# Linear attention of a decoder: the complement branch from the plain branch and a constant position matrix

## The edit

The features of one minus q and one minus k have the product of the plain ones plus six times the cosine of the angle between the two positions, so a constant 256 by 256 matrix (`distance`) times the values is added to the plain numerator, and its row sums (`distance_sum`) to the plain denominator. The complement rows, their turned queries, key sums, blocks and products are gone; ScalarE also writes the values unscaled (`v1`), and `distances` multiplies them. The product and the distances have a bank each by the parity of the batch. The last batch has its outputs in two halves, its two transposes apart, and the projection is in three parts, each with a bank. The order on all three engines is new, and two constants (256 KB and 2 KB) are loaded. `KV, QT, NUM, DIST` are 2, 3, 4, 6 after, and the waits on `at1_kv` and `at1_qTe` count one for a batch.

```diff
         den = big[:, 7752:7816].rearrange("p (t a h) -> p t a h", t=TPB, a=2)
-        KV, QT, OUT = 2, 4, 6
-        AT = 2 * (D + H)
+        den_sum = big[:, 7816:7848].rearrange("p (t h) -> p t h", t=TPB)
...
             def turned_values(b):
 
                 if b >= 2:
-                    act.wait_ge(s("at1_kv"), 2 * (b - 1))
+                    act.wait_ge(s("at1_kv"), b - 1)
+                    act.wait_ge(s("at1_dist"), b - 1)
                 act.wait_ge(s("at1_v"), b + 1)
                 for t in range(TPB):
                     for z in range(2):
-                        last = act.activation(rv[:, b % 2, t, z * D:z * D + D], ps[:, 1, t * D:t * D + D], ACT.Copy,
-                                              scale=sincos[:, t, z:z + 1])
-                last.then_inc(s("at1_rv"), 1)
+                        act.activation(rv[:, b % 2, t, z * D:z * D + D], ps[:, 1, t * D:t * D + D], ACT.Copy,
+                                       scale=sincos[:, t, z:z + 1])
+                act.activation(v1[:, b % 2, :, :], ps[:, 1, 0:TPB * D].rearrange("p (t c) -> p t c", t=TPB), ACT.Copy
+                               ).then_inc(s("at1_rv"), 1)
...
-            def complements(b):
-                act.wait_ge(s("at1_nrm"), b + 1)
-                if b >= 2:
-                    act.wait_ge(s("at1_kv"), 2 * (b - 1))
-                act.activation(qk1c[:, b % 2, :, :], qk1[:, b % 2, :, :], ACT.Copy, scale=-1.0, bias=1.0
-                               ).then_inc(s("at1_cmp"), 1)
...
+            def last_result(t, bank):
+                act.wait_ge(s("at1_aT"), B + t)
+                act.activation(attT.rearrange("p (t l b) -> p b t l", t=TPB, b=B)[:, B - 1, t, :],
+                               ps[:, bank, TPB * D:TPB * D + P], ACT.Copy).then_inc(s("at1_aTe"), 1)
...
 
                 if b >= 1:
                     dve.wait_ge(s("at1_out"), b)
-                for a in range(2):
-                    dve.wait_ge(s("at1_kv"), 2 * b + a + 1)
-                    halves = bd[:, a, :].rearrange("p (z c) -> p z c", z=2)
-                    v.tensor_tensor(halves[:, :, 0:D], ps[:, KV + a, 0:2 * D].rearrange("p (z c) -> p z c", z=2),
-                                    diag[:, :].unsqueeze(1).broadcast_to([P, 2, D]), ALU.mult)
-                    last = v.tensor_tensor(halves[:, :, D:D + H],
-                                           ps[:, KV + a, 2 * D:2 * D + 2].unsqueeze(2).broadcast_to([P, 2, H]),
-                                           diag_h[:, :].unsqueeze(1).broadcast_to([P, 2, H]), ALU.mult)
-                last.then_inc(s("at1_bd"), 1)
-
-            def outputs(b):
+                dve.wait_ge(s("at1_kv"), b + 1)
+                halves = bd[:, :].rearrange("p (z c) -> p z c", z=2)
+                v.tensor_tensor(halves[:, :, 0:D], ps[:, KV, 0:2 * D].rearrange("p (z c) -> p z c", z=2),
+                                diag[:, :].unsqueeze(1).broadcast_to([P, 2, D]), ALU.mult)
+                v.tensor_tensor(halves[:, :, D:D + H],
+                                ps[:, KV, 2 * D:2 * D + 2].unsqueeze(2).broadcast_to([P, 2, H]),
+                                diag_h[:, :].unsqueeze(1).broadcast_to([P, 2, H]), ALU.mult).then_inc(s("at1_bd"), 1)
+
+            def outputs(b, a=0, z=TPB):
+                n = z - a
                 dve.wait_ge(s("at1_out"), b + 1)
+                dve.wait_ge(s("at1_dist"), b + 1)
                 if b >= 2:
                     dve.wait_ge(s("at1_aT"), b - 1)
-                both = ps[:, OUT:OUT + TPB, 0:AT].rearrange("p t (a c) -> p t a c", a=2)
-                own.step(v.tensor_scalar(den[:, :, :, :], both[:, :, :, D:D + H], Z_EPS, None, ALU.max))
-                own.step(v.reciprocal(den[:, :, :, :], den[:, :, :, :]))
-                for t in range(TPB):
-                    own.mark(v.tensor_tensor(att2[:, t, :, :].rearrange("p a (h d) -> p a h d", d=DH),
-                                             both[:, t, :, 0:D].rearrange("p a (h d) -> p a h d", d=DH),
-                                             den[:, t, :, :].unsqueeze(3).broadcast_to([P, 2, H, DH]), ALU.mult))
-                own.wait()
-                v.tensor_tensor(att[:, b % 2, :, :], att2[:, :, 0, :], att2[:, :, 1, :], ALU.add).then_inc(s("at1_att"), 1)
-
+                plain = ps[:, NUM + b % 2, 0:TPB * (D + H)].rearrange("p (t c) -> p t c", t=TPB)[:, a:z, :]
+                far = ps[:, DIST + b % 2, 0:TPB * D].rearrange("p (t c) -> p t c", t=TPB)[:, a:z, :]
+                sides = den[:, a:z, :, :]
+                both = den_sum[:, a:z, :]
+                per_head = lambda rows: rows.rearrange("p t (h d) -> p t h d", d=DH)
+                spread = lambda rows: rows.unsqueeze(3).broadcast_to([P, n, H, DH])
+                own.step(v.tensor_tensor(sides, plain[:, :, D:D + H].unsqueeze(2).broadcast_to([P, n, 2, H]),
+                                         distance_sum[:, a:z, :].unsqueeze(3).broadcast_to([P, n, 2, H]), ALU.add))
+                own.step(v.tensor_scalar(sides, sides, Z_EPS, None, ALU.max))
+                own.step(v.reciprocal(sides, sides))
+                own.mark(v.tensor_tensor(both, sides[:, :, 0, :], sides[:, :, 1, :], ALU.add))
+                own.mark(v.tensor_tensor(per_head(apart[:, a:z, :]), per_head(far), spread(sides[:, :, 1, :]), ALU.mult))
+                own.wait(1)
+                own.step(v.tensor_tensor(per_head(shared[:, a:z, :]), per_head(plain[:, :, 0:D]), spread(both), ALU.mult))
+                v.tensor_tensor(att[:, b % 2, a:z, :], shared[:, a:z, :], apart[:, a:z, :], ALU.add
+                                ).then_inc(s("at1_att"), 1)
+
+            k1_rest(0)
             project(0)
+            k1_rest(1)
+            normalise(0)
+            project(1)
             ln_normalise("at1", 1)
-            k1_rest(0)
-            normalise(0)
-            k1_rest(1)
-            project(1)
             normalise(1)
             blocks(0)
             project(2)
@@ -1139,13 +1146,14 @@
             blocks(2)
             outputs(2)
             blocks(3)
-            outputs(3)
+            outputs(3, 0, 1)
+            outputs(3, 1, 2)
             dve.wait_ge(s("at1_bo"), B)
             def projected_sum(part):
                 a, z = ln_tiles("xa1", part)
-                dve.wait_ge(s("at1_wo"), a // 4 + 1)
+                dve.wait_ge(s("at1_wo"), part + 1)
                 xb = x[:, a:z, :]
-                own.mark(v.tensor_tensor(xb, xb, ps[:, KV + a // 4, a % 4 * D:(a % 4 + z - a) * D]
+                own.mark(v.tensor_tensor(xb, xb, ps[:, WO_BANKS[part], 0:(z - a) * D]
                                          .rearrange("p (n d) -> p n d", d=D), ALU.add))
                 ln_stats("xa1", part)
...
@@ -1569,7 +1577,6 @@
                     pe.wait_ge(s("ff0_pd"), NT - 1)
                 else:
                     pe.wait_ge(s("at1_sub"), b)
-                    pe.wait_ge(s("at1_rv"), b)
                 pe.wait_ge(s("ln_xnT"), ln("at1", 2) + TPB * b // 4 + 1)
                 pe.matmul(ps[:, 0, :].rearrange("p (t c) -> p t c", t=TPB), first_row[:, :],
                           bqkv1[:, 0:2, :].rearrange("p a d -> p (a d)").unsqueeze(1).broadcast_to([P, TPB, 2 * D]),
@@ -1579,6 +1586,8 @@
                     last = pe.matmul(ps[:, 0, t * 2 * D:(t + 1) * 2 * D], xnT[:, n * P:n * P + P], wqkv1[:, 0:2, :],
                                      start=False, stop=(t == TPB - 1))
                 last.then_inc(s("at1_qk"), 1)
+                if b >= 1:
+                    pe.wait_ge(s("at1_rv"), b)
                 pe.matmul(ps[:, 1, 0:TPB * D].rearrange("p (t c) -> p t c", t=TPB), first_row[:, :],
                           bqkv1[:, 2, :].unsqueeze(1).broadcast_to([P, TPB, D]), start=True, stop=False)
...
-            def keys_values(b, a):
+            def keys_values(b):
                 if b >= 1:
                     pe.wait_ge(s("at1_bd"), b)
-                rows = (qk1, qk1c)[a]
                 for t in range(TPB):
-                    last = pe.matmul(ps[:, KV + a, 0:2 * D + 2], rows[:, b % 2, t, D:2 * D], rv[:, b % 2, t, :],
+                    last = pe.matmul(ps[:, KV, 0:2 * D + 2], qk1[:, b % 2, t, D:2 * D], rv[:, b % 2, t, :],
                                      start=(t == 0), stop=(t == TPB - 1))
                 last.then_inc(s("at1_kv"), 1)
 
             def plain_side(b):
                 pe.wait_ge(s("at1_nrm"), b + 1)
-                turned_queries(b, 0)
+                turned_queries(b)
                 pe.wait_ge(s("at1_rv"), b + 1)
-                keys_values(b, 0)
-
-            def complement_side(b):
-                pe.wait_ge(s("at1_cmp"), b + 1)
-                turned_queries(b, 1)
-                keys_values(b, 1)
+                keys_values(b)
+
+            def distances(b):
+
+                pe.wait_ge(s("at1_rv"), b + 1)
+                if b < 2:
+                    pe.wait_ge(s("ctx_lo"), b + 1)
+                else:
+                    pe.wait_ge(s("at1_aTe"), b - 1)
```

(173 more changed lines are left out.)

## What the kernel has to compute

```python
q = softmax(to_heads(query @ Wq + bq)); k = softmax(to_heads(query @ Wk + bk))   # over the 8 of a head
v = to_heads(query @ Wv + bv)
comp_q = 1.0 - q; comp_k = 1.0 - k
idx = pi / 2 * arange(1, m + 1) / m          # m = 256; feat gives 16 features
feat = lambda x: concatenate([x * sin(idx), x * cos(idx)], axis=-1)
def branch(qf_, kf_):
    kv = einsum('bhld,bhlm->bhdm', kf_, v)
    z = 1.0 / maximum(einsum('bhld,bhd->bhl', qf_, kf_.sum(axis=2)), 1e-6)
    return einsum('bhld,bhdm,bhl->bhlm', qf_, kv, z)
attn = branch(feat(q), feat(k)) + branch(feat(comp_q), feat(comp_k))
out = attn.transpose(2, 0, 1, 3).reshape(tgt_len, bsz, embed_dim) @ Wo + bo
```

## Baseline

| | |
|---|---|
| time, median of 3 | 496.08 us |
| span of the profiled execution | 492.0 us |
| PE / weight loads busy | 436.6 us (89%) / 337.5 us (69%) |
| DVE busy | 342.3 us (70%) |
| ACT busy | 308.7 us (63%) |
| POOL busy | 135.5 us (28%) |
| linear attention, first maximum to first sum of the projection | 153.10 to 196.40 us |

### Profiler output for the unedited kernel

The page is one execution under the profiler, slowest core; times in us unless marked ns, Lnnn a source line. Parts: engine busy times, 40 slices in busy tenths (PEclk is TensorE's granted clock), DMA queues, the critical chain, the costliest instruction groups (busy, mean ns, idle before and its releaser), DMA issues.

```text
span 492.0 us, 8264 instructions
## 1 busy us (share of the span) xinstructions
PE 436.6 (89%) x2662; PEld 337.5 (69%) x2662; DVE 342.3 (70%) x977; ACT 308.7 (63%) x605; POOL 135.5 (28%) x207
## 2 busy tenths in 40 slices
PE   1999899978998986689888888999999999999994
PEld 0567677756735875467776656787878787878783
DVE  3476867767699664676876867776768686858563
ACT  1477686632384441346655677778787878787881
POOL 7292300222111100535555412222222222121222
PEclk9999999999998998679999999999999999999998
DMA  8213551000220000011111020102020202020201
GB/s 297 78 31 112 155 144 46 12 1 1 89 84 1 1 1 0 8 25 35 25 33 31 1 87 1 83 5 86 2 86 1 87 0 86 0 86 2 87 0 43
DMA packets 14054, 24.03 MB, mean 49 GB/s; under 512 B 4001, under 2 KB 10785, under 8 KB 12609
## 3 DMA queue, kind: packets, MB, share of 16 engines
q1 hardware_dynamic: 13584, 22.71, 14.1%
q10 hardware_dynamic: 432, 0.85, 0.5%
HBM read 19.29 MB, written 0.59 MB: 40 GB/s over the span
## 4 chain that ended last, share of the span: by engine, by line
PE 36%; issue 8%; DVE 7%; POOL 3%; ACT 2%; POOLq 0%; DVEq 0%
PE ps L1705 5%; PE ps L1707 4%; PE ps L1706 4%; PE ps L1743 4%; PE ps L1742 4%; PE ps L1741 4%; DVE masked L924 2%; POOL xnT L502 2%; PE ps L1408 2%; PE ps L1365 2%; PE ps L1375 1%; PE ps L1682 1%; DVE odif L959 1%; ACT bigr L775 1%; PE ps L1420 1%
## 5 line engine op out<-in xcount | busy, mean ns | idle before, releaser
L1199 DVE TENSOR_TENSOR bigr<-ps,bigr 128x512 fp32r<-128x512 f32 x128 | 86.0, 688 | 51.6 <-ACT ps L776 51.6
L775 ACT ACTIVATE bigr<-ps,b 128x512 fp32r<-128x512 f32 x128 | 89.9, 703 | 32.3 <-PE ps L1707 32.3
L627 ACT ACTIVATE big<-ps 128x512 f32<-128x512 f32 (+1 forms) x128 | 68.9, 549 | 48.0 <-PE ps L1375 46.5
L776 ACT ACTIVATE ps<-ps,b 128x512 f32<-128x512 f32 x128 | 86.8, 678 | 0.0
L502 POOL TENSOR_TENSOR xnT<-xnT,big 128x512 f32<-128x512 f32 x32 | 41.4, 1293 | 148.6 <-DVE big L1207 148.6
L1365 PE MATMUL ps<-bigr,qk 128*128 128x256 f32 (+1 forms) x256 | 62.5, 330 | 6.9 <-DVE nmax L931 2.8
L1705 PE MATMUL ps<-k1hi,w1hi 128*128 128x512 f32 x128 | 52.8, 412 | 2.7 <-DVE bigr L1199 2.3
L931 DVE TENSOR_REDUCE nmax<-ps 128x2 f32<-128x512 f32 x64 | 42.6, 687 | 17.4 <-PE ps L1365 16.8
L1365 PEld LDWEIGHTS ps<-bigr,qk 128*128 128x128 f32 x256 | 40.4, 196 | 20.3 <-issue 11.9
L1741 PE MATMUL ps<-bigr,w2hi 128*128 128x512 f32 x128 | 51.0, 398 | 0.0
L1707 PE MATMUL ps<-k1lo,w1hi 128*128 128x512 f32 x128 | 50.6, 396 | 0.0
(11 more groups left out here) (194 smaller groups left out, 785.0 us busy)
## 6 DMA issues: line engine op xcount, KB each, us to landing
big<-gates SPq DMA_DIRECT2D x8, 1024.0 KB, 4.4
bigr<-qk SPq DMA_DIRECT2D x112, 32.0 KB, 1.9
wi<-in_wi SPq DMA_DIRECT2D x4, 512.0 KB, 4.4
wo<-in_wo SPq DMA_DIRECT2D x4, 512.0 KB, 4.6
big<-in_sel SPq DMA_DIRECT2D x1, 1024.0 KB, 8.7
wo<-in_w SPq DMA_DIRECT2D x1, 1024.0 KB, 4.8
wi<-in_w SPq DMA_DIRECT2D x1, 1024.0 KB, 7.4
x<-in_x SPq DMA_DIRECT2D x1, 512.0 KB, 4.8
```

The costliest lines, as they stand in the source:

```text
L627: act.activation(prob[:, h % 8, c], ps[:, 2 + h % 2, c], ACT.Exp, scale=DH ** -0.5).then_inc(s(L + "_exp"), 1)
L775: act.activation(ghi[:, u % 2, c, :], ps[:, c, :], ACT.Gelu_apprx_tanh, bias=b1[:, u % E1, c:c + 1])
L776: act.activation(ps[:, c, :], ps[:, c, :], ACT.Gelu_apprx_tanh, bias=b1[:, u % E1, c:c + 1]).then_inc(s("ff1_gel"), 1)
L1199: v.tensor_tensor(glo[:, u % 2, c, :], ps[:, c, :], ghi[:, u % 2, c, :].bitcast(f32), ALU.subtract).then_inc(s("ff1_glo"), 1)
```

## On the chip

Run time went down by 1.6%.

The changed kernel takes 486.88 us (median of 5, 486.39 to 488.68), the one before 495.81 us (494.04 to 496.13) beside it: ratio 0.9839, 95% interval 0.9814 to 0.9863, so 8.9 us by the medians and 6.8 to 9.2 by the interval. The profiled executions differ by less: their spans are 492.0 and 486.9 us. The mean granted clock of the profiled execution after is 0.963; the other four have 0.970 to 0.974.

A forecast was written before the change was run, and what follows sets the result against it. TensorE was taken to pace the linear attention batches, with VectorE next. Rows 2 to 4 us earlier plus about 4.5 us off the tail gave 6.5 to 8.5 us, less a little for the clock: 489.0 us, range 485.5 to 493.5.

The forecast's parts named there:

- TensorE paced the batches: Linear attention: TensorE sets the pace at 8.24 us a batch; the change takes about 1.9 us off.
- ahead of the last normalised rows: Linear attention batches: the last rows should be normalised 2 to 4 us earlier.
- the halved product: TensorE, each batch: half of the 2.12 us attention product goes away.
- the distances: TensorE, each batch: eight added passes of distance times values, estimated at 0.9 us.
- the outputs on VectorE: VectorE, each batch: outputs take 2.4 us, including one more step.
- the next limit: Linear attention: VectorE then bounds a batch at 6.3 us, or 6.8 with hand-overs.
- The step that failed: Split of the gain: 2 to 4 us ahead of the last normalised rows, about 4.5 us in the tail.
- the tail: Last normalised rows to first projection sum: halved product, missing complement side and parts take about 4.5 us off 15.2.
- the clock: Granted clock, already 0.73 from 194 to 200: a little taken off, as TensorE with more gaps may lose it sooner.
- The rival, the clock falling inside the batches: Four batches: granted clock falls to half, passes take twice as long, about 499 us; chance of slower 0.06.

## Review

### Why the prediction was right in its time and wrong in where the time is won

The forecast was 489.0 us (485.5 to 493.5); the kernel took 486.88 us, against 495.81 before.

**Main cause: TensorE paced the batches, and it has about 1.9 us less to do in each.** This was forecast and holds. The attention products of two batches start 8.24 us apart before and 6.21 after. With almost exactly this much TensorE work put back (turned queries and attention product done twice, 1.93 us a batch) and all else as changed they are 8.05 apart, and the kernel takes 491.31 us: 4.4 of the 8.9 us by the medians are gone again, 3.8 of 8.0 by the ratios. From the second batch's normalised rows to the fourth's 17.57 us pass before, 14.29 after and 17.22 with the work put back, so this work is worth 3.3 us ahead of the last normalised rows, inside the 2 to 4 that were forecast there. The prices held: the halved product took 1.15 us (2.12 before), the distances 1.05, the outputs on VectorE 2.4 (165.15 to 167.54), and the step of 6.21 is near the 6.3 that was forecast for VectorE as the next limit.

**The step that failed: where the gain lies.** Forecast were 2 to 4 us ahead of the last normalised rows and 4.5 in the tail, the stretch from there to the first sum of the projection. The two profiled executions show 5.3 ahead (180.56 to 175.22) and 0.8 in the tail (15.84 to 15.07 us). The two misses have opposite signs, and that the time came out inside the range is in part luck:

- *Left out of the sum: the new order at the start.* The forecast counted work only. Exponentials ahead of the scaled values and the layer norm's second half moved back bring the second batch's normalised rows from 9.89 to 7.68 us behind the first maximum, the 2.2 us that the sum ahead of the tail lacks. Undone in the changed kernel, this costs 2.1 us by the medians (489.01) and 0.9 by the ratios, with intervals that overlap. On the kernel before, the stretch from the first maximum to the first sum did not become shorter by it in the profile (43.29 and 43.30 us): TensorE, with all its passes, had used up the lead by the third batch's normalised rows. The time of that kernel was 1.5 us less by the ratio all the same, and where this comes from is open.
- *Not seen: a new wait.* The third batch's distances go to the bank from which ScalarE still has to evict the first batch's transposes, and ScalarE does the fourth batch's values first. TensorE stands 2.29 us. With this eviction moved ahead the wait is 0.99 us, the third product comes 6.22 us behind the second and not 7.21, and the kernel takes 485.45 us, 1.4 less. TensorE waits here for an eviction that reads other columns of the bank than those it writes. This is the guard that the Trainium skill, PSUM — Partial Sum Buffer, section "PSUM bank collisions raise a hardware error", asks for, by bank and not by address; the trace agrees that it is kept.
- *Not priced: the clock behind the wait.* The forecast took off only a little for the clock. In the profiled execution the granted clock falls right behind the wait, to 0.54 and 0.61, and the third product comes 1.7 us later than in an execution where nearly the same wait (2.30 us) left it at 1.00. This execution is the slowest of the five, by 1.5 us and more; whether the others had the fall is not known, as only the trace of this one is at hand.
- *Oversized: the rest of the tail.* With the shorter wait and the clock at 1.00 behind it the tail took 12.42 us, 3.4 less than before and not 4.5. So of the 3.7 us that are missing in the profile about 1.7 are the low clock, 1.0 the wait and 1.1 the size. Of the terms in it only the parts were measured by themselves: outputs and projection in parts shorten the stretch from the last product to the first sum from 7.32 to 5.42 us in the changed kernel and from 7.68 to 5.67 in the kernel before. Whole again they cost 1.2 us (488.12, an interval that overlaps); alone on the kernel before they bring 1.9 us (493.70 beside 495.56). The clock has a share here too: the first eight projection passes took 2.07 us in the changed kernel, with the clock at 0.50 from 188 on, and 1.16 at 1.00 in the kernel with the work put back.

**The rival, the clock falling inside the batches,** which would have led to about 499 us, came true in small. From 174 to 178 us the profile after shows the lower of the two levels (1.2 instead of 2.4 GHz) for most of the time. The whole stage did not run at the low level, so the gain stood. The Trainium skill, TensorE: Matmul & The Clock Gate, section "What's actually happening", gives 1.2 and 2.4 GHz as the two states that one sees; windows with other values here (0.54, 0.61, 0.93) are then mixtures, and windows of 2 us with the low level throughout do read 0.50 (188 to 190) and others 1.00.

**What reached the end.** The first sum is 6.1 us earlier in the profiled execution, the end 5.1. From the first sum to the first evicted rows of the next attention 7.82 us pass after (190.29 to 198.11) and 7.05 before (196.40 to 203.45), so 0.8 us are given back there; from 194 to 200 the clock is at 0.50, 0.73 before, but no run separates the clock from the new order of the projection. The times differ by 8.9 us and the profiled spans by 5.1 because the two profiled executions are not typical: the one after is 1.8 us above its median, the one before an estimated 2.0 below. So the lengths read from this pair of traces say where time went in them, and the price of a part is better taken from the times. The single undoings (4.4, 2.1, 1.2) add up to 7.7 of the 8.9 us by the medians, and to 5.8 of 8.0 by the ratios (3.8, 0.9, 1.1).

### What to carry to other kernels

When one engine paces a pipeline, its work per step is the price of a step: check it by putting the removed work back as repeats, with all else left as it is. Count the order as a change of its own; here the earlier start shortened the stage in the traces only where the pacing engine had room behind it. When two products share a bank, look up who evicts it last and what stands ahead of that eviction in its engine's order. Before two profiles are set against each other, look up where each profiled execution lies among the times of its kernel.

### What was not expected of the hardware

- The same wait of TensorE, 2.29 and 2.30 us at the same place of two kernels that are equal up to there, was followed by a granted clock of 0.54 in one execution and 1.00 in the other. With the old order at the start the wait was 2.42 us, and the turned queries behind it were slow again (1.92 us). One profile is not enough to tell what such a wait costs.
- In the kernel before with only its tail in parts, the clock was at 0.50 from 182 to 184 us, where the kernel before has 1.00; its first sum came no earlier (196.43 and 196.40) though the last stretch was 2.0 us shorter, and its time was still 1.9 us less.
